# Graph attention layer: W_O and x turned in 32x32 blocks by VectorE, loads reordered, weight product behind the first y

**Profiler page.** The page is one execution under the profiler, slowest core; times in us unless marked ns, Lnnn a source line. Parts: engine busy times, 40 slices in busy tenths (PEclk is TensorE's granted clock), DMA queues, the critical chain, the costliest instruction groups (busy, mean ns, idle before and its releaser), DMA issues.

```text
span 585.1 us, 9010 instructions
## 1 busy us (share of the span) xinstructions
PE 564.4 (96%) x2826; PEld 477.5 (82%) x2826; DVE 433.3 (74%) x993; ACT 345.8 (59%) x677; POOL 171.6 (29%) x180
## 2 busy tenths in 40 slices
PE   8999999999999999999999999999999999999924
PEld 7888888888888888888888888888888888888812
DVE  4744778787787778787787778787787779788573
ACT  5544456656665656656665656656664755657534
POOL 1121415060522415060422415060422515060111
PEclk9999999999999999999999999999999999999966
DMA  8960707346181726445171827336092836402111
GB/s 288 191 99 1 73 0 73 144 51 156 25 131 72 108 108 72 144 49 142 30 137 72 107 108 72 143 41 141 33 140 75 97 118 68 148 1 103 42 72 72
DMA packets 152246, 54.79 MB, mean 94 GB/s; under 512 B 133796, under 2 KB 133796, under 8 KB 152228
## 3 DMA queue, kind: packets, MB, share of 16 engines
q1 hardware_dynamic: 152064, 54.54, 45.4%
q10 hardware_dynamic: 164, 0.03, 0.0%
HBM read 37.78 MB, written 16.78 MB: 93 GB/s over the span
## 4 chain that ended last, share of the span: by engine, by line
PE 96%; DVE 2%; ACT 1%; POOL 0%; issue 0%; POOLq 0%; DVEq 0%
PE ring L910 67%; PE p_banks L821 12%; PE o_bank L821 8%; PE ring L843 3%; PE turn_bank L940 2%; PE turn_bank L821 2%; PE turn_bank L954 1%; PE p_banks L849 1%; ACT x_res L480 1%; DVE x_res L746 0%; POOL rstd L376 0%; PE p_banks L815 0%; POOL rstd L363 0%; DVE k_sb L730 0%; DVE att L723 0%
## 5 line engine op out<-in xcount | busy, mean ns | idle before, releaser
L356 POOL TENSOR_TENSOR p_mix<-p_sb,p_far 64x256 f32<-64x256 f32 x64 | 46.8, 732 | 274.8 <-ACT p_far L467 272.3
L910 PE MATMUL ring<-xt_hi,tri_lo 128*128 128x512 f32 x320 | 124.6, 389 | 0.0
L910 PE MATMUL ring<-xt_hi,tri_hi 128*128 128x512 f32 x320 | 124.5, 389 | 0.0
L910 PE MATMUL ring<-xt_pair,tri_hi 128*128 128x512 f32 x320 | 124.5, 389 | 0.0
L555 DVE TENSOR_TENSOR y_both<-ring,y_both 128x512 fp32r<-128x512 f32 x128 | 86.9, 690 | 40.7 <-ACT y_both L390 34.4
L337 POOL TENSOR_TENSOR xt_pair<-xt_raw,xt_hi 128x512 fp32r<-128x512 f32 x64 | 88.9, 1400 | 57.8 <-ACT xt_hi L426 55.7
L910 PE MATMUL ring<-wvo_hi,xt_hi 128*128 128x512 f32 x256 | 102.8, 402 | 0.0
L910 PE MATMUL ring<-wvo_hi,xt_pair 128*128 128x512 f32 x256 | 100.4, 392 | 0.0
L910 PE MATMUL ring<-wvo_lo,xt_hi 128*128 128x512 f32 x256 | 100.2, 391 | 0.0
L390 ACT CAST y_both<-ring 128x512 fp32r<-128x512 f32 x128 | 73.2, 583 | 32.4 <-PE ring L910 32.1
L390 ACT CAST u_hi<-ring 128x512 fp32r<-128x512 f32 x64 | 37.4, 584 | 84.0 <-PE ring L910 84.0
(11 more groups left out here) (148 smaller groups left out, 805.9 us busy)
## 6 DMA issues: line engine op xcount, KB each, us to landing
x_in<-in_x_dram SPq DMA_DIRECT2D x64, 256.0 KB, 5.7
x_res<-in_x_dram SPq DMA_DIRECT2D x16, 1024.0 KB, 5.1
out_dram<-x_res SPq DMA_DIRECT2D x64, 256.0 KB, 2.0
x_res<-in_L_gnn_W_lang_dram SPq DMA_DIRECT2D x4, 256.0 KB, 3.9
x_in<-in_L_gnn_W_O_dram SPq DMA_DIRECT2D x4, 256.0 KB, 5.5
x_res<-in_L_gnn_W_grav_dram SPq DMA_DIRECT2D x4, 256.0 KB, 6.2
xt_raw<-in_L_gnn_W_V_dram SPq DMA_DIRECT2D x4, 256.0 KB, 6.7
mask<-in_adj_dram ACTq DMA_DIRECT2D x2, 16.0 KB, 5.5
```

Source lines behind the costliest of these rows:

```text
L356: nc.gpsimd.tensor_tensor(p_mix[rows, pair], p_sb[rows, pair, :, :, h, :], p_far[rows, pair], ALU.add).then_inc(mix_ready, 1)
L910: done = nc.tensor.matmul(dst[:], lhs_t, rhs, start=m == 0, stop=m == len(terms) - 1)
```

**Starting point.**

| what | value |
|---|---|
| median of the runs | 587.38 us |
| profiled execution, its own time | 586.8 us |
| its span | 585.1 us |
| mean granted TensorE clock | 0.983 of full speed |
| TensorE matmuls busy | 564.4 us, 96% |
| VectorE, ScalarE, GpSimd busy | 433.3, 345.8, 171.6 us |
| VectorE, one 128x512 remainder from a bank (L555) | 690 ns mean |

**Task.**

```python
z_l, z_g, v = h @ W_lang.T, h @ W_grav.T, h @ W_V.T
zn = z_l / max(norm(z_l), EPS)
A_l = relu(zn @ zn.T) * not_eye
A_g = exp(-max(sq + sq.T - 2 z_g @ z_g.T, 0) / (2 sigma**2)) * not_eye
K = w_l * row_stochastic_causal(A_l) + (1 - w_l) * row_stochastic_causal(A_g)
x = layernorm(x + (K @ v) @ W_O.T)
```

**Patch.** W_O is loaded in 32x32 blocks into x_res[1] and turned by VectorE through xt_raw; TensorE's transposes of it are gone. x's block loads are issued second on SyncE's queue, grav's rows on ScalarE's queue, W_V's rows third into x_res[0], W_O fourth. The head's banks are lang in the ring and grav in the four others. On ScalarE and VectorE x of group 0 is taken ahead of the triangles. The weight product stands behind the first iteration's y fills, and in that iteration two inner products come ahead of u 0.

```diff
@@ SyncE
-            for k, w in (("lang", w_lang), ("o", w_o), ("grav", w_grav), ("v", w_v)):
+            load_weight("lang", w_lang)
-            sp.wait_ge(ring_ready, W_O_AT + C)
             load_squares(0)
+            sp.wait_ge(w_hi["lang"], C)
+            sp.wait_ge(w_lo["lang"], C)
+            load_weight("v", w_v)
+            sp.wait_ge(w_hi["grav"], C)
+            sp.wait_ge(w_lo["grav"], C)
+            for q in range(QUADS):
+                sp.dma_start(x_res[1][q * SQ:(q + 1) * SQ].rearrange("s c (j r) -> s c j r", r=SQ),
+                             w_o_sq[q]).then_inc(wo_loaded, DMA)
             sp.wait_ge(xt_turned, C)
             load_squares(1)
+            sp.wait_ge(w_hi["v"], C)
+            sp.wait_ge(w_lo["v"], C)
+            load_residual(0)
+            sp.wait_ge(wo_turned, C)
+            load_residual(1)
@@ ScalarE
-            weight_hi("lang")
+            weight_hi("lang", range(0, 2))
+            for c in range(C):
+                act.dma_start(raw["grav"][:, c, :], weight_rows(w_grav)[:, c, :]).then_inc(w_loaded["grav"][c], DMA)
+            weight_hi("lang", range(2, C))
...
             weight_hi("grav")
+            for c in range(C):
+                transposed_hi(0, 0, c)
             act.wait_ge(scalars_spread, 1)
...
             for r in range(C):
                 triangle_hi(LANG, r)
-            stage_hi(W_O_AT, wo_t_hi)
-            weight_hi("v")
             for r in range(C):
                 triangle_hi(GRAV, r)
-            for c in range(C):
-                transposed_hi(0, 0, c)
-            stage_hi(W_VO_AT, wvo_hi)
+                weight_hi("v", (r,))
@@ ScalarE, first iteration (VectorE has the remainders at the same places)
                 take_hi("y", LANG, 3)
                 normalize(0)
+                if first:
+                    turned_wo_hi(0)
+                    turned_wo_hi(1)
                 take_hi("y", LANG, 0)
                 take_hi("y", GRAV, 0)
                 normalize(1)
+                if first:
+                    turned_wo_hi(2)
+                    turned_wo_hi(3)
...
+                if first:
+                    for r in range(C):
+                        hi_of_bank(wvo_hi[:, r, :], vo_banks[r][:], W_VO_AT + r + 1)
+                    copy_p(0)
+                    take_hi("u", 0)
@@ VectorE
+            def turn_wo(c):
+                if c == 0:
+                    dve.wait_ge(wo_loaded, QUADS * DMA)
+                dve.wait_ge(xt_lo_done, c + 1)
+                nc.vector.transpose(xt_raw[:, c, :], x_res[1][:, c, :]).then_inc(wo_turned, 1)
...
             weight_lo("grav")
+            for c in range(C):
+                turn_squares(0, c)
             for r in range(C):
                 triangle_lo(LANG, r)
-            stage_lo(W_O_AT, wo_t_hi, wo_t_lo)
-            weight_lo("v")
...
             for r in range(C):
                 triangle_lo(GRAV, r)
+                weight_lo("v", (r,))
             for c in range(C):
-                turn_squares(0, c)
-            stage_lo(W_VO_AT, wvo_hi, wvo_lo)
+                turn_wo(c)
@@ TensorE
-            for c in range(C):
-                transpose_chunk(head[(W_O_AT + c) % HEAD], raw["o"], c)
             pe.wait_ge(w_lo["grav"], C)
             for r in range(C):
+                if r == C - 1:
+                    pe.wait_ge(exps_ready, 2)
                 for c in range(C):
                     block_row("grav", GRAV_AT, r, c)
+            def weight_products():
+                pe.wait_ge(ident_ready, 1)
+                pe.wait_ge(w_lo["v"], C)
+                pe.wait_ge(wo_lo_done, C)
+                pe.wait_ge(ring_lo, FIRST)
...
+                    if use in EARLY and first:
+                        pe.wait_ge(ring_lo, LANG_AT + EARLY.index(use) + 1)
...
+                        if first and use == EARLY[0]:
+                            pe.wait_ge(ring_lo, LANG_AT + C)
+                        if first and use[1:] == (GRAV, 0):
+                            pe.wait_ge(ring_lo, GRAV_AT + C)
...
                 fill("y", GRAV, 1)
+                if first:
+                    weight_products()
+                    pe.wait_ge(ring_lo, W_VO_AT + 2)
+                    inner_products(0)
+                    inner_products(1)
+                    fill("u", 0)
```

More of the change, by code:

```diff
@@ L73, in graph_attention_kernel @@
     LAST_Y = USES[7]
+    EARLY = USES[0:4]
     RING = 4
[L77 to L80, removed]
+    LANG_AT, GRAV_AT = 0, C
+    FIRST = 2 * C
+    W_VO_AT = FIRST + 2 * C
+    BEFORE = FIRST + C
+    assert len(USES) % RING == 0 and BEFORE % RING == 0 and C == RING
     SQ = 32
@@ L85, in graph_attention_kernel @@
     x_sq = x.rearrange("b n d -> (b n) d").rearrange("(g j s) (c q r) -> g q s c j r", g=G, s=SQ, c=C, r=SQ)
+    w_o_sq = w_o.rearrange("(j s) (c q r) -> q s c j r", s=SQ, c=C, r=SQ)
     x_t = x.rearrange("b n d -> (b n) d").rearrange("(g t p) d -> g p t d", t=T, p=P)
@@ L132, in graph_attention_kernel @@
         u_lo = [sb(f"u_lo{i}", [P, T, D], F32R) for i in range(2)]
-        raw = {"lang": x_res[0], "grav": x_res[1], "v": xt_raw, "o": x_in}
+        raw = {"lang": x_res[0], "grav": x_res[1], "v": x_res[0], "o": x_res[1]}
         split = {
@@ L178, in graph_attention_kernel @@
         head = ring + p_bank + [turn_bank, o_bank]
-        w_loaded = {k: [sem(f"w_{k}_loaded{c}") for c in range(C)] for k in ("lang", "grav", "v", "o")}
+        vo_banks = p_bank + [turn_bank, o_bank]
+        w_loaded = {k: [sem(f"w_{k}_loaded{c}") for c in range(C)] for k in ("lang", "grav", "v")}
+        wo_loaded = sem("wo_loaded")
+        wo_turned, wo_hi_done, wo_lo_done = sem("wo_turned"), sem("wo_hi_done"), sem("wo_lo_done")
         w_hi = {k: sem(f"w_{k}_hi") for k in split}
@@ L218, in graph_attention_kernel, with uses_to @@
         normed = sem("normed")
-        def uses_to(i, use):
-            return BEFORE + len(USES) * i + USES.index(use) + 1
+        def uses_to(i, use, first=False):
+            return (FIRST if first and use[0] == "y" else BEFORE) + len(USES) * i + USES.index(use) + 1
         def bank_of(use):
@@ L244, in each_iteration @@
         def each_iteration(eng, body):
-            body(0, 0, finish=False, close=False)
+            body(0, 0, finish=False, close=False, first=True)
             body(1, 1, close=False)
@@ L259, in _, with load_weight @@
         def _(sp):
-            for k, w in (("lang", w_lang), ("o", w_o), ("grav", w_grav), ("v", w_v)):
+            def load_weight(k, w):
                 for c in range(C):
                     sp.dma_start(raw[k][:, c, :], weight_rows(w)[:, c, :]).then_inc(w_loaded[k][c], DMA)
+            load_weight("lang", w_lang)
             def load_squares(g):
@@ L342, in _, with body @@
                 transposed_lo(0, 0, c)
-            def body(i, parity, main=True, finish=True, close=True, last=False):
+            def body(i, parity, main=True, finish=True, close=True, last=False, first=False):
                 def lo_of_next(c):
@@ L382, in _, with weight_hi @@
         def _(act):
-            def weight_hi(k):
-                for c in range(C):
+            def weight_hi(k, chunks=range(C)):
+                for c in chunks:
                     act.wait_ge(w_loaded[k][c], DMA)
@@ L394, in triangle_hi @@
                 act.wait_ge(ring_ready, n + 1)
-                done = nc.scalar.mul(tri_hi[:, k, row_start[r], :], head[n % HEAD][:, 0:P], 0.5)
+                done = nc.scalar.mul(tri_hi[:, k, row_start[r], :], head[n][:, 0:P], 0.5)
                 if r < C - 1:
@@ L398, in triangle_hi @@
                         tri_hi[:, k, row_start[r] + 1:row_start[r] + C - r, :].rearrange("p b d -> p (b d)"),
-                        head[n % HEAD][:, P:(C - r) * P])
+                        head[n][:, P:(C - r) * P])
                 done.then_inc(ring_hi, 1)
-            weight_hi("lang")
+            weight_hi("lang", range(0, 2))
+            for c in range(C):
+                act.dma_start(raw["grav"][:, c, :], weight_rows(w_grav)[:, c, :]).then_inc(w_loaded["grav"][c], DMA)
+            weight_hi("lang", range(2, C))
             act.dma_start(scalars[:, 0:1], gate_logit).then_inc(scalars_loaded, DMA)
@@ L407, in _, with turned_wo_hi, transposed_hi @@
             weight_hi("grav")
-            def stage_hi(at, dst):
-                for c in range(C):
-                    hi_of_bank(dst[:, c, :], head[(at + c) % HEAD][:], at + c + 1)
+            def turned_wo_hi(c):
+                act.wait_ge(wo_turned, c + 1)
+                nc.scalar.copy(wo_t_hi[:, c, :], xt_raw[:, c, :]).then_inc(wo_hi_done, 1)
+            def transposed_hi(g, parity, c):
+                act.wait_ge(xt_turned, C * g + c + 1)
+                nc.scalar.copy(xt_hi[parity][:, c, :], xt_raw[:, c, :]).then_inc(xt_hi_done, 1)
+            for c in range(C):
+                transposed_hi(0, 0, c)
             act.wait_ge(scalars_spread, 1)
@@ L417, in _, with body @@
                 triangle_hi(LANG, r)
```

(106 more changed lines are left out.)

**After the run.** The edit cost 0.56% of the run time.

| | before | after |
|---|---|---|
| median of five runs | 587.37 us | 590.36 us |
| lowest to highest | 586.67 to 587.71 | 589.79 to 591.33 |
| profiled execution, its own time | 586.8 us | 591.0 us |
| its span | 585.1 us | 589.3 us |

The ratio is 1.0056, 95% interval 1.0042 to 1.0071: the kernel is 3.0 us slower. The profiled execution is one of the longer of the five and that of the kernel before one of the shorter, so the traces show 4.2 us more rather than 3.0.

The account below looks back on a forecast made before the run. TensorE was taken to bound the head and the loop behind; -1.9 us for the transposes plus 2.0 us of stall gave +0.1, and 0.3 was added for small stalls: 587.8 us, range 585.8 to 589.8.

Parts of the forecast that it names:

- the place: Head: TensorE never idles after warm-up begins, so only its work or new idle time there moves the end.
- what goes: Head: the sixteen W_O transposes on TensorE, from 13.26 to 15.16, go and give back 1.9 us.
- where the stall is: Fifth y fill: TensorE, four banks filled at 27.9, idles 2.0 us until VectorE, turning late W_O, is ready at 29.9.
- a little more idle time ahead of y: Ahead of y: triangles behind x's turns on ScalarE idle TensorE a little; the later wait absorbs it, no size given.
- The mis-sized term: Head loads: three weights and two block loads, started at 2 us, in at 24 to 27 us, W_O last, likeliest 26.5.

**Why the prediction was wrong.**

The prediction said no change (587.8 us, 585.8 to 589.8) and the kernel took 590.36 us, 0.56% more. The main cause: x's block load, moved into the head's first microseconds, lands at 19.1 us, and the new order needs it by about 15 to 16.5. With x of group 0 alone loaded in 2 KB rows instead of 128-byte blocks, the kernel took 586.07 us, 4.3 us less and 0.2% below the kernel before, although W_O still came in blocks and all orders stayed. Loading x in rows also lets W_V and W_O follow earlier on the same queue and spares TensorE a wait for two small loads, so what each of these gave is not told apart. That a late x costs by itself is seen with eight matmuls on zeros in TensorE's idle stretch: no wait for the small loads was left, the clock stayed at 1.00, TensorE came to y at 22.83, and then it waited 1.9 us for the triangles behind x and 0.5 at the fifth y fill; the kernel still took 590.3 us.

**Right: the place. Only in part: what goes.** The prediction held that only TensorE's time in the head decides. The traces bear this out: from the first point that all kernels have in common behind the head to the end, it is 530.2 to 530.3 us in each of them. It also held that taking out W_O's sixteen transposes gives back 1.9 us. The kernel with x in rows kept 1.2 us of them by the medians (587.29 to 586.07) and 0.5 by its trace. There the lang product ended 0.9 us later than before (13.84 against 12.95), TensorE waited 0.29 us for grav's remainders, and the grav product took 7.88 us in place of 7.67, so TensorE began y at 22.32 where, without a stall, 20.9 was possible (worked out below). The lang product ended later for a reason that no run shows.

**Wrong: where the stall is.** The prediction held that W_O's late arrival would make TensorE wait 2.0 us at the fifth y fill, and that this wait would absorb "a little more idle time ahead of y". The wait there was 0.41 us. The rest lay ahead: against the kernel before, TensorE lost 1.12 us to the scalars' load, 0.34 to grav's remainders, 1.74 to the lower clock of the grav product (9.41 us from 14.63 to 24.04, where it took 7.67), 0.91 and 0.94 to the triangles. With the 0.41 that is 5.46 us, less 1.90 for the transposes 3.56. Most of the other 0.6 of the trace's 4.19 lies in y's 60 matmuls: they took 14.42 us in three stretches (3.64, 3.66 and 7.12), and 13.70 in one stretch with x in rows. This sum says where TensorE lost time, not why: with the eight matmuls on zeros the clock stayed at 1.00 and the time at 590.3 us, since y still began 5.82 us behind x's first turn.

**The step that failed: no deadline was worked out for x.** Its chain is fixed: four executions put the first y fill 5.82 or 5.83 us behind x's first turn (the changed kernel, and those with W_O in rows, with the matmuls on zeros, and with grav ahead of x). In between lie x's turns, their high parts on ScalarE, and the lang triangles on both engines. Without a stall y would have begun at 33.81 - 10.98 (the weight product) - 1.90 = 20.9, so x had to be in by 15.1; by the 22.32 at which TensorE came to y with x in rows, by 16.5. Before the change x landed at 26.0 and harmed nothing, because the weight product covered it. The change took that cover away and moved the load forward by less than it needed.

**The mis-sized term.** The three weights and two block loads were put at 24 to 27 us; W_O's turns started at 30.5. By the same rates x itself, behind two weights, would have been in at 14.3 to 15.8 us, on its deadline, so even a right look at x would have rested on this term; it landed at 19.1. The rates were read from stretches with one kind of load, and the sum left no room for the last piece's landing (W_O's came 5.9 us behind its last issue) or for the mixture: 6 to 8 us moved 154 GB/s after the change and 340 before. The prediction quoted a better price and did not use it: x's block load had taken 10.8 us from its first issue to its first turn (15.19 to 26.01, with two loads of x in rows issued behind it from 21.4 on). With 10.8 for each block load the same sum, an estimate, gives 18.2 us for x and 31.7 for W_O, close to the 19.1 and 30.5 measured. The Trainium skill, in "DMA: Bandwidth & Descriptors", section "Specifications", asks for 512 bytes or more per piece for the full rate. This trace agrees in kind: 398 GB/s for rows of 2 KB, 122 to 124 for pieces of 128 bytes. In "Rules for kernel authors" the same page of the Trainium skill says that spreading loads over issuing engines adds no bandwidth. The runs agree so far as they go: with grav's rows ahead of x on one queue x landed at 18.2, with grav on the second queue between 17.5 and 21.0.

**W_O was a second limit just behind the first.** VectorE let the fifth y fill go at 33.6, and TensorE had got there at 33.2. That is one reason why repairs of what hangs behind x gave little; the scatter of x's landing is another: W_O in rows 589.29 us, the lang triangles ahead of x's turns 590.53, both together 590.06. I had expected 587.4 to 588.0 of the last and was wrong: x landed at 20.95 in it, TensorE waited 0.64 us for x itself, and before that 2.26 us for the scalars. What W_O's blocks cost by themselves, between nothing and about 1 us, is not settled; with x early they cost no wait of TensorE.

**What to carry to other kernels.**

When work is moved from in front of a consumer to behind it, its time stops covering the loads of that consumer: work out anew by when each load must land, from the fixed chain between its landing and its first use, and compare with the bytes ahead of it, at the price of a whole load from issue to landing and not of its best stretch. A load that was harmless at 26 us can be late at 19. Where two limits lie within half a microsecond, removing either shows little; take away what both hang on.

**What the runs showed of the hardware.**

- The landing of x's blocks scattered from 17.5 to 21.0 us over five kernels whose loads up to there were the same, and the runs scatter more too: those of the changed kernel range over 1.5 us, those of the kernel with x in rows over 0.8.
- SyncE's issue of four block loads took 11.6 us beside grav's rows and 6.1 us before, so the queue held up W_V, whose buffer was free at 9 us, until 14.4.
- The granted clock fell to 0.50 behind idle times of 1.12 and 0.34 us in the changed kernel and stayed at 1.00 behind 0.56 and 0.34 us in the one with W_O in rows, where the grav product then took 8.3 us in place of 9.4, its own wait of 0.17 us included. With grav ahead of x on one queue it fell to 0.50 in y, behind waits of 0.64 and 0.94 us; in the kernel with W_O in rows it stayed at 1.00 through two waits of 0.94 us in y.
- VectorE's 128x512 subtraction with both inputs in SBUF took 1.19 to 1.26 us, where GpSimd's remainders of x ran beside it (the kernels with the lang triangles ahead of x's turns), and 0.68 us in the changed kernel.
